# Expert-weight split one iteration later in a software-pipelined attention and routing stage, with new instruction orders and PSUM banks

**Profiler page.** One profiled execution on the slowest core, in us unless ns is written; L12 is line 12 of the kernel. 1 busy time (PEld: TensorE's weight loads), 2 busy tenths in 40 slices (PEclk: granted clock), 3 DMA queues, 4 the chain that ended last, 5 costly groups with the idle time before them and its releaser, 6 DMA issues.

```text
span 940.8 us, 25588 instructions
## 1 busy us (share of the span) xinstructions
PE 877.7 (93%) x6558; PEld 698.0 (74%) x6559; DVE 687.6 (73%) x2917; ACT 553.0 (59%) x1307; POOL 433.0 (46%) x426
## 2 busy tenths in 40 slices
PE   1899999999975999999999999989999999999998
PEld 1688888888864899999999999745555565555563
DVE  3689999999864665555555556788888888888863
ACT  2688888888752455555555555455565555555554
POOL 2128888888876920020010002366666665656400
PEclk9999999999985999999999999999999999999999
DMA  5411212211111422222222222133443333344322
GB/s 184 146 35 51 71 53 65 67 50 59 36 38 58 131 60 65 61 81 66 66 73 59 64 71 74 41 104 118 155 140 115 109 113 106 115 142 141 112 79 90
DMA packets 88617, 81.45 MB, mean 87 GB/s; under 512 B 26894, under 2 KB 81568, under 8 KB 86256
## 3 DMA queue, kind: packets, MB, share of 16 engines
q1 hardware_dynamic: 78624, 62.21, 21.1%
q0 software_dynamic: 8784, 18.16, 6.4%
q10 hardware_dynamic: 1152, 0.39, 0.2%
HBM read 57.46 MB, written 23.27 MB: 86 GB/s over the span
## 4 chain that ended last, share of the span: by engine, by line
PE 59%; issue 3%; DVE 3%; DMA 1%; ACT 1%; POOL 0%; DVEq 0%; ACTq 0%; POOLq 0%
PE banks L2187 13%; PE banks L2170 10%; PE banks L2317 8%; PE banks L2309 7%; PE banks L2285 6%; PE banks L2195 5%; PE banks L2179 2%; PE banks L2226 2%; PE banks L2252 1%; PE banks L2215 1%; PE banks L2243 1%; DMA gate_bc<-gates_dram 1%; PE banks L2261 1%; PE banks L2331 1%; PE banks L2205 1%
## 5 line engine op out<-in xcount | busy, mean ns | idle before, releaser
L1501 POOL DMA_INDIRECT expert_rows<-slots_out,slot_c x128 | 140.2, 1095 | 105.2 <-DVE ys L1748 74.4
L1740 DVE TENSOR_TENSOR prod<-banks,act 128x342 f32<-128x342 f32 x136 | 70.0, 515 | 102.1 <-ACT act L1558 101.9
L363 POOL DMA_INDIRECT slots_in<-flat,slot_now x120 | 121.6, 1013 | 34.4 <-issue 32.6
L1558 ACT ACTIVATE act<-banks 128x342 f32<-128x342 f32 x136 | 62.1, 457 | 96.4 <-PE banks L2187 96.4
L2170 PE MATMUL banks<-w_sb,prodT 128*128 x816 | 118.5, 281 | 0.0
L2170 PEld LDWEIGHTS banks<-w_sb,prodT 128*128 128x128 f32 x816 | 101.5, 191 | 5.0 <-issue 0.8
L2187 PE MATMUL banks<-w_hi,xT_hi 128*128 x272 | 98.8, 363 | 0.1
L2309 PE MATMUL banks<-h,ew 128*128 128x512 f32 x192 | 96.7, 600 | 0.0
L2187 PE MATMUL banks<-w_hi,xT_lo 128*128 x272 | 87.2, 321 | 0.0
L2187 PE MATMUL banks<-w_lo,xT_hi 128*128 x272 | 86.9, 320 | 0.0
L1575 ACT ACTIVATE h<-banks,eb 128x512 f32<-128x512 f32 x96 | 63.7, 681 | 13.5 <-PE banks L2285 13.3
(11 more groups left out here) (308 smaller groups left out, 2333.4 us busy)
## 6 DMA issues: line engine op xcount, KB each, us to landing
gate_bc<-gates_dram SPq DMA_DIRECT2D x16, 1536.0 KB, 6.4
xs<-slots_in SPq DMA_DIRECT2D x136, 64.0 KB, 1.8
slots_out<-ys SPq DMA_DIRECT2D x68, 128.0 KB, 1.9
base_all<-in_x SPq DMA_DIRECT2D x16, 256.0 KB
out<-ob SPq DMA_DIRECT2D x16, 256.0 KB
w_lo<-in_w SPq DMA_DIRECT2D x1, 2736.0 KB, 10.2
adjt<-in_adj_t SPq DMA_DIRECT2D x32, 64.0 KB
slots_in<-flat,slot_now POOLq DMA_INDIRECT x128
```

The costliest lines, as they stand in the source:

```text
L363: G.indirect_dma_start(out=slots_in, out_offset=bass.IndirectOffsetOnAxis(ap=slot_now0[p][:, n:n + 1], axis=0), in_=flat[p][:, n // 2, :], ...
L1501: G.indirect_dma_start(out=rows[p][:, n, :], out_offset=None, in_=slots_out[0:filled(g) * P, :], in_offset=bass.IndirectOffsetOnAxis(ap=sl ...
L1558: S.activation(act1[:, u % 2, :], banks[1 + u % 2][:, 0:HIDP], ACT.Silu).then_inc(silu_done, 1)
L1740: V.tensor_tensor(prod[:, u % 2, 0:HIDP], banks[3 + u % 2][:, 0:HIDP], act1[:, u % 2, :], ALU.mult).then_inc(prod_done, 1)
```

**Old kernel.**

| | before |
|---|---|
| median of 3 runs | 942.57 us |
| the profiled execution's own time | 942.71 us |
| its span in the profile | 940.8 us |
| TensorE (matmuls) busy | 877.7 us, 93% |
| TensorE weight loads busy | 698.0 us, 74% |
| VectorE busy | 687.6 us, 73% |
| ScalarE busy | 553.0 us, 59% |
| GpSimd busy | 433.0 us, 46% |

**Task.**

```python
x = x + _L0_gnn_ref(_layernorm(x), adj, weight, bias)       # adj @ (x @ w) + b
# _L0_ffn_ref on _layernorm(x):
h = _rmsnorm(x, ln1_w)
q, k, v = h @ wq.T, h @ wk.T, h @ wv.T                      # 4 heads of 32; rotary on q and k
att = softmax(where(causal, q @ k.T / sqrt(32), -1e30))
x = x + (att @ v) @ wo.T
flat = _rmsnorm(x, ln2_w)
probs = softmax(flat @ router_w.T)
tp, ti = top_k(probs, 2)
for e in range(8):
    out = out + weights[:, e:e+1] * ((silu(flat @ w1[e].T) * (flat @ w3[e].T)) @ w2[e].T)
x = x + out
...
# then a second graph layer, normalised by the degrees of adj, and a second mixture of 6 experts
```

**Patch.** The 16 parts of the split are done in iterations 2, 3 and 4 in place of 1, 2 and 3, and stand behind `xn_` in ScalarE's order. The three steps of the graph layer on TensorE move from `g[2]` to `g[1]`, one iteration earlier as that engine counts. The order of steps on every engine and the bank of nearly every product are new; the waits before a product follow from the bank's new last reader. Every computed operation is kept, with its shape. The four engines' orders in full, and the waits by three examples:

```diff
-            B_DEG = 6
-            B_GNNT = 5
+            B_DEG = 7
+            B_GNNT = 7
             B_GNN = 5
-            B_HT = 0
-            B_V = 4
-            B_PQ = 6
-            B_PQS = 5
-            B_PK = 4
-            B_PKS = 0
-            B_PRT = (1, 7)
-            B_Y = (2, 3)
-            B_YT = 1
+            B_HT = 6
+            B_V = 6
+            B_PQ = 1
+            B_PQS = 6
+            B_PK = 2
+            B_PKS = 5
+            B_PRT = (3, 0)
+            B_Y = (1, 4)
+            B_YT = 0
             B_WO = 0
-            B_F2T = 7
-            B_LOGITS = 7
+            B_F2T = 0
+            B_LOGITS = 4
             B_RANK = 7
             B_SC = 1
...
+            FIRST_PART = 2
             PARTS = (range(0, 6), range(6, 11), range(11, 16))
-            LAST_STEP = "car"
+            LAST_STEP = "keep"
...
-            router = Steps(sem("router"), "lg carb top topi dtop topf oh sel rk ohr ssum slotf slot keep car")
+            router = Steps(sem("router"), "lg top topi topf oh carb sel rk ssum dtop ohr car slotf slot keep")
...
 # GpSimd
                     def body(g, p):
+                        rstd0(g[0])
+                        sc(0, but_last(g[5]), p[5])
+                        sc(1, but_last(g[5]), p[5])
+                        sc(4, but_last(g[5]), p[5])
+                        rms(g[4])
+                        sc(6, but_last(g[5]), p[5])
                         sc(3, but_last(g[5]), p[5])
+                        rstd1(g[1])
+                        sc(5, but_last(g[5]), p[5])
+                        sc(2, but_last(g[5]), p[5])
                         sc(7, but_last(g[5]), p[5])
-                        rstd0(g[0])
-                        sc(4, but_last(g[5]), p[5])
-                        sc(1, but_last(g[5]), p[5])
-                        sc(2, but_last(g[5]), p[5])
-                        rstd1(g[1])
-                        sc(0, but_last(g[4]), p[4])
-                        sc(5, but_last(g[4]), p[4])
-                        sc(6, but_last(g[4]), p[4])
-                        rms(g[3])
...
 # ScalarE (wl_ on VectorE alike)
-                        if isinstance(i, int) and 1 <= i <= len(PARTS):
-                            if i == 1:
+                        if isinstance(i, int) and 0 <= i - FIRST_PART < len(PARTS):
+                            if i == FIRST_PART:
                                 act.wait_ge(ld_w, 16 * 8)
                                 act.wait_ge(ld_big, 16)
-                            for n in PARTS[i - 1]:
+                            for n in PARTS[i - FIRST_PART]:
...
                     def body(g, p, i):
+                        vd(g[4])
                         hp_(g[3])
+                        yTc(g[5])
+                        hi(g[3])
+                        f_(g[3])
                         ssq(g[5])
                         f2Tc(g[5])
-                        tT_(g[2])
-                        hi(g[3])
                         exp(g[4])
+                        xn_(g[1])
+                        prTc(g[4])
+                        flat_(g[5], p[5])
                         wh_(i)
-                        flat_(g[5], p[5])
-                        prTc(g[4])
-                        f_(g[3])
-                        xn_(g[1])
-                        yTc(g[4])
-                        vd(g[3])
+                        tT_(g[1])
...
 # VectorE
                     def body(g, p, i):
+                        degc(g[1])
+                        top_(g[5])
+                        kr(g[3])
+                        topi_(g[5])
+                        qr(g[3])
+                        topf_(g[5])
+                        st0(g[0])
+                        oh_(g[5])
+                        rden_(g[4])
+                        carb(g[5])
+                        sel_(g[5])
+                        yn_(g[4])
+                        nmr_(g[2])
+                        mv0(g[0])
+                        rk(g[5])
+                        ssum(g[5])
+                        wl_(i)
+                        dtop_(g[5])
+                        ohr_(g[5])
+                        car(g[5])
+                        var0(g[0])
+                        x1_(g[1])
                         slotf_(g[5])
-                        qs(g[3])
+                        base(g[5])
                         slot(g[5], p[5])
-                        kr(g[3])
-                        qr(g[3])
-                        wl_(i)
-                        nmr_(g[2])
-                        st0(g[0])
+                        max_(g[3])
+                        lo(g[2])
                         f2_(g[4])
...
                         sub(g[3])
...
                         nm0(g[0])
                         if first(g[0]):
                             weights()
...
+                        st1(g[1])
+                        ssv_(g[4])
+                        ks(g[2])
+                        mv1(g[1])
+                        qs(g[2])
+                        qc(g[2])
+                        kc(g[2])
+                        lg_(g[4])
                         var1(g[1])
...
 # TensorE, three of the waits
                     def scores(g):
...
-                            if exists(g):
-                                pe.wait_ge(at["vd"], g + 1)
...
                     def rank(g):
...
-                            if exists(g + 1):
-                                pe.wait_ge(at["prTc"], g + 2)
...
+                            if exists(g + 4):
+                                pe.wait_ge(at["tT"], g + 5)
...
                     def pks(g):
...
+                            if exists(g + 1):
+                                pe.wait_ge(at["x1"], g + 2)
...
                     def body(g):
-                        deg_(g[2])
+                        yT_(g[5])
+                        scores(g[4])
+                        hT(g[3])
                         wo_(g[5])
-                        scores(g[4])
+                        deg_(g[1])
+                        pks(g[3])
+                        pqs(g[3])
                         f2T_(g[5])
-                        gnnT(g[2])
-                        hT(g[3])
+                        pq(g[3])
+                        pk(g[3])
                         logits(g[5])
-                        gnn(g[2])
-                        pks(g[3])
                         prT_(g[4])
-                        pk(g[3])
-                        pqs(g[3])
+                        v(g[3])
+                        gnnT(g[1])
                         y(g[4])
+                        gnn(g[1])
                         rank(g[5])
-                        pq(g[3])
-                        v(g[3])
-                        yT_(g[4])
```

More of the change, by code:

```diff
@@ L897, in deg_ @@
                         if g is not None:
-                            if exists(g - 2):
-                                pe.wait_ge(at["qc"], g - 1)
+                            if exists(g - 5):
+                                pe.wait_ge(router.sem, router.at("rk", g - 5))
+                            elif exists(g - 1):
+                                pe.wait_ge(at["tT"], g)
                             elif exists(g - 1):
@@ L911, in gnnT @@
                         if g is not None:
[L912 to L915, removed]
+                            if exists(g):
+                                pe.wait_ge(at["degc"], g + 1)
+                            elif exists(g - 5):
+                                pe.wait_ge(router.sem, router.at("rk", g - 5))
                             elif exists(g - 1):
@@ L963, in pq @@
                         if g is not None:
-                            if exists(g + 1):
-                                pe.wait_ge(at["degc"], g + 2)
+                            if exists(g - 1):
+                                pe.wait_ge(at["max"], g)
+                                pe.wait_ge(at["sub"], g)
+                            elif exists(g - 2):
+                                pe.wait_ge(at["rden"], g - 1)
+                                pe.wait_ge(at["yn"], g - 1)
                             elif exists(g - 1):
@@ L974, in pqs @@
                         if g is not None:
[L975 to L978, removed]
+                            if exists(g):
+                                pe.wait_ge(at["hi"], g + 1)
+                                pe.wait_ge(at["lo"], g + 1)
+                            elif exists(g - 1):
+                                pe.wait_ge(at["vd"], g)
                             elif exists(g - 1):
@@ L1017, in v @@
                             if exists(g):
[L1018 to L1021, removed]
+                                pe.wait_ge(at["qs"], g + 1)
+                            elif exists(g):
+                                pe.wait_ge(at["hi"], g + 1)
+                                pe.wait_ge(at["lo"], g + 1)
                             elif exists(g - 1):
@@ L1036, in scores @@
```

(58 more changed lines are left out.)

67 lines of the change are left out of this document (13 added, 54 removed).

**Predicted.** The prediction took TensorE to bound the steady first stage and ScalarE's wait for the expert weights to bound the start; 6 us (start) + 3.5 (steady) + 0 (drain) = 9.5 off 942.6 gave 933.0 us, range 927.0 to 940.0.

**Effect.** The edit saved 1.7% of the run time.

The changed kernel takes 927.36 us (median of 4 runs, 923.52 to 929.8) against 942.05 us for the kernel before (4 runs, 939.26 to 943.94). The ratio is 0.9831, with a 95% interval of 0.9807 to 0.9854: 15 us faster by the medians. The forecast was 933 us, so its direction held and its size was too small.

The account below looks back on a forecast made before the run.

Parts of the forecast that it names:

- The start: Start of the first stage: xn of group 0 ahead of the split brings 8 us, less 2 us, so 6 us.
- The chain: Start of the first stage: steps followed to a first projection near 28 us in place of 35.88, 8 us earlier.
- The discount: Start of the first stage: 2 us taken off because the later weight parts fall where the pipeline is fuller.
- The steady iterations: Steady first stage: scores no longer wait for v copies; VectorE at 95% lets through 3.5 us, about 0.25 an iteration.
- The drain: Last iterations of the first stage, where the pipeline empties: same chain of dependences, so 0 us.

**Why the prediction was right in direction and too small.**

The main cause of the measured 15 us is that two separate things were won, and both were larger than forecast. ScalarE no longer stands in front of the expert weights' load before it can normalise the first group: the later split alone, in the old orders, took 934.86 us against 942.8, 8 us less. And the new orders and banks let VectorE work without a gap: with the start undone and the layout kept, the kernel took 935.31 us, 7 us less. 8 and 7 make the 15 that the medians show.

**The start.** The prediction followed the chain to a first projection near 28 us, 8 us earlier, and then took off 2 us for weight parts that fall where the pipeline is fuller. The first projection came at 29.41 us, and undoing the start in the new layout cost the full 8 us. The chain was right, and this term was 2 us too small. The discount wasn't earned at this size, though its mechanism exists: with the parts one iteration later still, the kernel took 931.12 us, 4 us more. What the start hangs on is narrower than the prediction had it. With xn ahead of the split, moving the parts back to iterations 1 to 3 changed nothing (927.64 us).

**The steady iterations: the step that failed.** The prediction said that VectorE, at 95%, lets only part of the gain through, 0.25 us an iteration and 3.5 us in all. The iteration fell from 15.17 to about 14.45 us, 0.7 us. So 8.1 us came from there by the trace, over 11 iterations. The row that the prediction used had the size in it: VectorE busy 19.09 of 20 us leaves 0.91 / 20 * 15.17 = 0.69 us an iteration, and the changed kernel has VectorE busy for 20.00 of 20 us. A bound at 95% lets the gain through up to the bound, and I priced it at a third of that without a reason from a row. That 0.69 fits so well is partly luck of the 20 us cut out: over six whole iterations VectorE had 0.94 us of 15.18 idle, and 0.73 of it was won.

That this is the bound isn't only read from busy shares. An extra VectorE fill of 485 ns in each iteration left the old one at 15.18 us and lengthened the new one by 0.3 us; 0.5 us of extra products on TensorE lengthened the old one by 0.5 us and the new one by 0.1. The limit passed from TensorE's chain to VectorE, not wholly, since the new iteration pays 0.3 of 0.49 us and a little of TensorE's work too. TensorE's own busy figure didn't tell: it read 19.44 of 20 us in the old kernel and 19.95 in the new one, where extra work on it was nearly free. The Trainium skill's page "Perfetto Trace Analysis", section Identifying the Most-Contended Engine, warns that matmul busy time is a poor measure of how close an engine is to its limit while occupancy serves for VectorE; these four runs agree.

**The drain: the term that was missing.** The prediction gave it 0, since the chain of dependences of a group is the same. The chain of a single group is, but a pipeline that runs empty goes at the pace of what each group waits for in the group before it. In the old layout the next scores waited for the copies of v, and these stood in ScalarE's queue behind the copy of yT: 6.35 to 6.5 us from y, the products with v of one group, to the scores of the next. In the new one the copies run beside the normalisation of y, and it takes 3.0 to 3.35 us. In the last three groups that is 9.7 us won, of which 3.9 us are given back between the scores and the next y. From group 11's arrival at its slots to group 14's it took 38.6 us in place of 45.2, so the term of 0 measured 6.5 us in that execution.

With the copies moved back behind the yT copy in the drain iterations alone, the same stretch took 51.5 us and the kernel 941.95 us, 14.6 us slower than as changed. So their place is enough to lose the drain's gain and more. Of the 12 us that y to y took longer there in the last three groups, 8.1 us lie between y and the scores; the rest lies behind the scores, in part because TensorE's granted clock was 0.50 on the last such stretch, where the changed kernel had 0.88. That the place of the copies is all of the gain isn't shown, since other steps of the drain changed too.

Against these gains stands one loss that the prediction didn't have: with the start undone, the new layout brings group 0 to its slots at 76.27 us, 3.9 us later than the old one did. The diff has the router's steps on VectorE one iteration later (`g[5]` in place of `g[4]`), which may be the reason; no run separates it. Layout by the trace: 3.9 later at first, 8.1 won in the steady part, 4.8 in its drain, 9.0 in all, of which the medians show 7.

**What stays open.** Which of the new places is needed for the 0.7 us wasn't separated. The wait of the scores for the v copies was the visible one, and two attempts to remove it within the old order made the kernel slower (956.6 and 978.01 us); by their traces the engines then waited for rank, q_rot or f2. The same page of the Trainium skill, "Perfetto Trace Analysis", says in its section Optimization Strategy that a gap repeating on the engine that should be saturated can mean a lack of buffers. Here yT and the scores shared bank 1 in the old layout; but the run that gave yT another bank, together with three changes of order, took 978.01 us, and none changed the bank alone. So no run here shows whether the bank was the cause.

**What to carry to other kernels.**

When the gap of one engine is removed, the gain ends at the next engine's idle time: read that off whole iterations (here 0.94 us of 15.18, of which 0.73 was won), and confirm it by a small dummy operation on each engine, since that shows which one an iteration pays for. Price the start, the steady iterations and the drain of a software pipeline apart; in the drain look for what group n + 1 waits for in group n, through each engine's order and not by data alone. In such an order the steps are not independent: copies that came 3.6 us late cost 3 to 5 us an iteration, and one wait removed by hand let others show.

**What the runs showed that I had not expected.**

A late step can cost more than its delay. With the v copies behind the copy of yT in every iteration they ended 3.6 us later after y. The iteration went from 14.45 to 17 to 20 us, 18.9 on average, and the granted clock, averaged between 100 and 240 us, was 0.89 where it had been 1.00. TensorE had idled up to 3.2 us ahead of the scores.

The granted clock also falls where the stage runs empty. It is the first number behind the five busy times in these rows of the changed kernel:

```profile
260.00:270.00 10.00, 4.86 (x62) 3.86 (x61) 5.01 (x34) 4.60 (x16) 6.06 (x7) 1.00 0.13 41
270.00:280.00 10.00, 1.56 (x15) 1.31 (x15) 5.15 (x36) 1.90 (x5) 7.95 (x8) 0.61 0.12 40
```

and of the changed kernel without the scores' wait for the v copies:

```profile
260.00:270.00 10.00, 7.02 (x57) 6.05 (x57) 4.19 (x32) 3.63 (x8) 5.95 (x7) 0.51 0.12 41
```

At 0.51 TensorE runs at about the lower of its levels, 1.2 GHz, at 1.00 at 2.4. The two programs differ by one wait, and from group 11's arrival at its slots to group 14's they took 38.6 and 40.9 us. Whether the clock falls before or after the last products differs from run to run, which may be part of the 6 us between the fastest and slowest run of the changed kernel; that wasn't tried.

DMA issues of one queue can hold up a load that matters later. In the changed kernel the adjacency of group 2 was issued at 25.26 us, behind 16 fills that took the queue from 15.85 to 24.86; with the fills behind it, the first projection came 1.5 us earlier.
